# Second edge stage of a two-layer graph network: steps written out, exponentials' transposition and scans placed between long products

### What does this kernel compute?

```python
x = x + _L0_gnn_ref(_layernorm(x), edge_index, edge_weight, edge_attr_64, ...)
x = x + _L0_ffn_ref(_layernorm(x)[None], ...)[0]        # 8 experts, 2 per token
x = x + _L1_gnn_ref(_layernorm(x), src, dst, W_qkv, b_qkv, W_out, b_out)
x = x + _L1_ffn_ref(_layernorm(x)[None], ...)[0]

def _L1_gnn_ref(h, src, dst, W_qkv, b_qkv, W_out, b_out):
    qkv = (h @ W_qkv + b_qkv).reshape(n, 3, H, DH)
    q, k, v = qkv[:, 0], qkv[:, 1], qkv[:, 2]
    score = jnp.einsum('ehd,ehd->eh', q[dst], k[src]) * SCALE
    mx = jax.ops.segment_max(score, dst, num_segments=n)
    ex = jnp.exp(score - mx[dst])
    denom = jax.ops.segment_sum(ex, dst, num_segments=n)
    attn = ex / denom[dst]
    msg = attn[:, :, None] * v[src]
    h_new = jax.ops.segment_sum(msg, dst, num_segments=n)
    h_out = jnp.transpose(h_new, (0, 2, 1)).reshape(n, DIM)
    return (h_out + h) @ W_out + b_out
```

### Which lines change?

The loop of 20 steps becomes one of 100, which with 110 groups is never entered: all steps are written out. On TensorE, the transposition of the exponentials moves from the end of the second step of a chunk into the middle of the third step's query product, and `grow` right behind that product. On ScalarE, the copy of the exponentials moves to the start of the third step, and the exponentials themselves behind the copy of `spread`. On VectorE, in the third step the product with the keys goes ahead of the messages and of the rescaling; the first scan and the product `mine` go ahead of the product with the keys, with what depends on them behind it; and the copy of `carried` moves to the last step of the chunk before.

```diff
--- before.py
+++ after.py
@@ -303,9 +303,10 @@
     end = (kind.COUNT - before) // size
     for r in range(-before, size):
         step(lambda ahead: kind(0, r + ahead))
-    with eng.Fori(1, end) as it:
-        for q in range(size):
-            step(lambda ahead: kind(it, q + ahead))
+    if end > 1:
+        with eng.Fori(1, end) as it:
+            for q in range(size):
+                step(lambda ahead: kind(it, q + ahead))
     for r in range(size * end, kind.COUNT + after + 1):
         step(lambda ahead: kind(0, r + ahead))
 
@@ -1646,7 +1647,7 @@
 class Edges:
 
 
-    COUNT, UNROLL, RING, CHUNK = NIG, 20, 10, CH // IG
+    COUNT, UNROLL, RING, CHUNK = NIG, 100, 10, CH // IG
 
     def __init__(self, it, q):
         self.n = it * self.UNROLL + q
@@ -1687,7 +1688,7 @@
 
     nc = c.nc
     R, DM, ROW, LAG = Edges.RING, D + H, 2 * D + H, 6
-    CHAIN = 7
+    CHAIN = 4
     with ExitStack() as s:
         idx = c.sb("a_idx", [P, R, IG], I32, s)
         rows = c.sb("a_rows", [P, R * IG, ROW], F32, s)
@@ -1715,8 +1716,8 @@
         s_rows = [c.sem(f"a_rows{p}") for p in range(R)]
         names = ("idx", "hot", "hotT", "spread", "q", "prod", "score", "msg", "agg", "acc", "dgate", "agate", "apart")
         s_idx, s_hot, s_ht, s_sp, s_q, s_pr, s_sc, s_msg, s_agg, s_acc, s_dg, s_ag, s_ap = (c.sem("a_" + n) for n in names)
-        names = ("scT", "chain", "ends", "tails", "scans", "carries", "diff", "fall", "exp", "factor", "first", "grow", "exT", "ex", "rescaled", "next", "new")
-        s_sT, s_v, s_en, s_tl, s_cs, s_ca, s_df, s_fl, s_exp, s_f, s_fi, s_gr, s_xT, s_ex, s_rs, s_next, s_new = (c.sem("a_" + n) for n in names)
+        names = ("scT", "chain", "ends", "tails", "scans", "carries", "diff", "fall", "exp", "factor", "first", "grow", "exT", "ex", "rescaled", "next", "new", "run", "mine", "carriedkept")
+        s_sT, s_v, s_en, s_tl, s_cs, s_ca, s_df, s_fl, s_exp, s_f, s_fi, s_gr, s_xT, s_ex, s_rs, s_next, s_new, s_run, s_mine, s_kept = (c.sem("a_" + n) for n in names)
         four = lambda g: slice(g.slot * IG, (g.slot + 1) * IG)
         with nc.Block() as block:
             @block.sync
@@ -1745,30 +1746,13 @@
                 act.preload_act_table_set("natural_log_exp_and_others")
 
                 def step(at):
-                    g = at(4)
-                    if real(g):
-                        need(act, s_ag, (s_rows[g.slot], g.turn * 64))
-                        nc.scalar.copy(idx[:, g.slot, :], c.src_i[:, bass.ds(g.n * IG, IG)]).then_inc(s_idx, 1)
-                    g = at(3)
-                    if real(g):
-                        need(act, s_ag, (s_agg, g.n - R + 1), (s_hot, g.n))
-                        for j in range(IG):
-                            nc.scalar.activation(apart[:, j, :], c.iota_n[:, :], ACT.Abs, bias=c.dst_rel[:, bass.ds(g.n * IG + j, 1)], scale=-1.0).then_inc(s_ap, 1)
-                        need(act, s_ag, (s_ap, (g.n + 1) * IG))
-                        nc.scalar.activation(hot[:, four(g), :], apart[:, :, :], ACT.Relu, bias=1.0, scale=-1.0).then_inc(s_hot, 1)
                     i = at(0)
-                    if i.place == 1 and closed(i.chunk - 1):
+                    if i.place == 2 and closed(i.chunk - 1):
                         ch = i.chunk - 1
-                        need(act, s_ag, (s_df, ch + 1), (s_xT, ch))
-                        nc.scalar.activation(exT[:, :], diff[:, :], ACT.Exp, scale=SCALE).then_inc(s_exp, 1)
-                        need(act, s_ag, (s_fl, ch + 1), (s_fi, 2 * ch))
-                        nc.scalar.activation(factor[:, :], fall[:, :], ACT.Exp, scale=SCALE).then_inc(s_f, 1)
                         need(act, s_ag, (s_xT, ch + 1))
                         t = 0
                         while t < CH // IG:
-                            at_slot = at(t - 1 - CH // IG)
+                            at_slot = at(t - 2 - CH // IG)
                             k = 1
                             while t + k < CH // IG and at_slot.slot + k < R:
                                 k += 1
@@ -1778,16 +1762,35 @@
                                                       exs[:, t * IG * H:(t + k) * IG * H].rearrange("p (t h) -> p t h", h=H))
                             t += k
                         last.then_inc(s_ex, 1)
+                    g = at(4)
+                    if real(g):
+                        need(act, s_ag, (s_rows[g.slot], g.turn * 64))
+                        nc.scalar.copy(idx[:, g.slot, :], c.src_i[:, bass.ds(g.n * IG, IG)]).then_inc(s_idx, 1)
+                    g = at(3)
+                    if real(g):
+                        need(act, s_ag, (s_agg, g.n - R + 1), (s_hot, g.n))
+                        for j in range(IG):
+                            nc.scalar.activation(apart[:, j, :], c.iota_n[:, :], ACT.Abs, bias=c.dst_rel[:, bass.ds(g.n * IG + j, 1)], scale=-1.0).then_inc(s_ap, 1)
+                        need(act, s_ag, (s_ap, (g.n + 1) * IG))
+                        nc.scalar.activation(hot[:, four(g), :], apart[:, :, :], ACT.Relu, bias=1.0, scale=-1.0).then_inc(s_hot, 1)
+                    h = at(2)
+                    if real(h):
+                        need(act, s_ag, (s_ht, h.n + 1), (s_q, h.n - 1))
+                        nc.scalar.copy(spread[:, h.pair, :, :].rearrange("p a n -> p (a n)"), hT[:, :]).then_inc(s_sp, 1)
+                    if i.place == 1 and closed(i.chunk - 1):
+                        ch = i.chunk - 1
+                        need(act, s_ag, (s_df, ch + 1), (s_xT, ch))
+                        nc.scalar.activation(exT[:, :], diff[:, :], ACT.Exp, scale=SCALE).then_inc(s_exp, 1)
+                        need(act, s_ag, (s_fl, ch + 1), (s_fi, 2 * ch))
+                        nc.scalar.activation(factor[:, :], fall[:, :], ACT.Exp, scale=SCALE).then_inc(s_f, 1)
                     if i.place == 2 and closed(i.chunk):
 
                         need(act, s_ag, (s_df, i.chunk), (s_cs, 2 * i.chunk))
                         nc.scalar.copy(new[:, :], c.new[:, bass.ds(i.chunk, 1), :].rearrange("p a n -> p (a n)")).then_inc(s_new, 1)
                         nc.scalar.copy(passes[:, :, :], c.passes[:, :, bass.ds(i.chunk, 1), :].rearrange("p w a t -> p w (a t)")).then_inc(s_new, 1)
-                    h = at(2)
-                    if real(h):
-                        need(act, s_ag, (s_ht, h.n + 1), (s_q, h.n - 1))
-                        nc.scalar.copy(spread[:, h.pair, :, :].rearrange("p a n -> p (a n)"), hT[:, :]).then_inc(s_sp, 1)
                 rounds(act, step, 4, LAG + 1, Edges)
 
             @block.tensor
@@ -1813,8 +1816,18 @@
                         wins = both >> 1, (both + 1) >> 1
                         need(pe, None, (s_sp, g.n + 1), (s_pr, g.n - 1), own=True)
                         for j in range(IG):
+                            if j == CT and i.place == 2 and closed(ch):
+                                pe.wait_ge(s_exp, ch + 1)
+                                tr(exs, exT[:, :], c.ident[:, :]).then_inc(s_xT, 1)
                             last = mm(qp[g.pair][:, j * D:(j + 1) * D], spread[:, g.pair, j, :], window(c.q, wins[j // CT]), start=True, stop=True)
                         last.then_inc(s_q, 1)
+                    if i.place == 2 and closed(ch):
+                        if not real(g):
+                            pe.wait_ge(s_exp, ch + 1)
+                            tr(exs, exT[:, :], c.ident[:, :]).then_inc(s_xT, 1)
+                        need(pe, None, (s_fi, 2 * ch + 2), (s_ex, ch + 1), own=True)
+                        mm(grow, first[:, :], diag[:, :], start=True, stop=True).then_inc(s_gr, 1)
                     m = at(-LAG)
                     if real(m):
                         moved = ahead.take(i.step, "sums", m.n) & 1
@@ -1843,14 +1856,6 @@
 
                         need(pe, None, (s_en, ch + 1), own=True)
                         mm(tails, c.rows_of_head[:, :], ends[:, :, :].rearrange("p a t -> p (a t)"), start=True, stop=True).then_inc(s_tl, 1)
-                    if i.place == 1 and closed(ch):
-                        need(pe, None, (s_exp, ch + 1), own=True)
-                        tr(exs, exT[:, :], c.ident[:, :]).then_inc(s_xT, 1)
-                    if i.place == 1 and closed(ch):
-                        need(pe, None, (s_fi, 2 * ch + 2), (s_ex, ch + 1), own=True)
-                        mm(grow, first[:, :], diag[:, :], start=True, stop=True).then_inc(s_gr, 1)
                 pe.wait_ge(s_none, 1)
                 rounds(pe, step, 4, LAG + 1, Edges)
 
@@ -1873,23 +1878,26 @@
                         need(dve, s_dg, (s_v, ch * CHAIN + count[0]))
                     return link
 
-                def step(at):
-                    i = at(0)
-                    ch = i.chunk - 1
-                    a = at(-LAG - 1)
-                    if real(a):
-                        w = ahead.take(i.step, "sums", a.n)
-                        need(dve, s_dg, (s_agg, a.n + 1), (s_acc, a.n), *([(s_rs, 2 * a.chunk + 2)] if a.place == 0 else []))
```

(87 more changed lines are left out.)

### What does the profiler show before the change?

One profiled execution on the slowest core, in us unless ns is written; L12 is line 12 of the kernel. 1 busy time (PEld: TensorE's weight loads), 2 busy tenths in 40 slices (PEclk: granted clock), 3 DMA queues, 4 the chain that ended last, 5 costly groups with the idle time before them and its releaser, 6 DMA issues. The chain is left out here.

```text
span 2168.5 us, 42934 instructions
## 1 busy us (share of the span) xinstructions
PE 1775.5 (82%) x10388; PEld 1548.7 (71%) x10389; DVE 1534.9 (71%) x2788; ACT 1070.4 (49%) x2353; POOL 1146.4 (53%) x1169
## 2 busy tenths in 40 slices
PE   4699999999999989639946778888888888866278
PEld 3499999999999978629935556666666666645267
DVE  5388888888888836525546578888888788847722
ACT  1677777777777736314401254444444454316133
POOL 0376666666666501644425377776667677512112
PEclk7799999999999989769977899999999999978579
DMA  3443333333333212134306476666556666423310
GB/s 100 131 122 106 106 107 108 104 107 106 106 107 104 82 49 76 68 132 121 117 27 207 153 199 190 186 184 174 169 167 176 173 175 176 134 63 127 121 40 31
DMA packets 132542, 267.46 MB, mean 123 GB/s; under 512 B 24030, under 2 KB 75888, under 8 KB 132407
## 3 DMA queue, kind: packets, MB, share of 16 engines
q0 software_dynamic: 63456, 191.61, 30.4%
q1 hardware_dynamic: 68534, 73.21, 11.0%
q10 hardware_dynamic: 416, 1.18, 0.1%
HBM read 225.34 MB, written 42.50 MB: 124 GB/s over the span
## 5 line engine op out<-in xcount | busy, mean ns | idle before, releaser
L318 POOL DMA_INDIRECT e_rows<-h_table,e_idx x440 | 453.7, 1031 | 213.8 <-issue 106.9
L1739 POOL DMA_INDIRECT a_rows<-kv_table,a_idx x440 | 460.9, 1047 | 184.9 <-issue 144.3
L1816 PE MATMUL a_q<-q,a_spread 128*128 x880 | 246.2, 429 | 9.7 <-ACT a_spread L1790 5.9
L618 PE MATMUL e_w<-w2h,e_hidl 128*128 128x256 f32 x880 | 247.7, 304 | 2.9 <-DVE e_msg L703 2.9
L588 PE MATMUL e_agg<-e_msg,e_hot 128*128 128x256 f32 x880 | 246.1, 402 | 0.0
L1840 PE MATMUL a_agg<-a_rows,x 128*128 128x264 f32 x880 | 226.8, 403 | 0.0
L619 PE MATMUL e_w<-w2l,e_hidh 128*128 128x256 f32 x880 | 226.4, 280 | 0.0
L1816 PEld LDWEIGHTS a_q<-q,a_spread 128*128 128x128 f32 x880 | 177.3, 209 | 42.0 <-issue 13.0
L703 DVE TENSOR_TENSOR e_msg<-e_w,e_rows 128x1024 f32<-128x1024 f32 x110 | 134.7, 1225 | 93.4 <-PE e_w L622 91.8
L1758 ACT ACTIVATE a_apart<-iota_n,dst_rel 128x128 f32<-128x128 f32 x440 | 140.8, 392 | 107.3 <-PE a_agg L1840 106.8
L1840 PEld LDWEIGHTS a_agg<-a_rows,x 128*128 128x128 f32 x880 | 169.9, 202 | 25.0
(11 more groups left out here) (454 smaller groups left out, 4218.2 us busy)
## 6 DMA issues: line engine op xcount, KB each, us to landing
e_ea<-in_eaT SPq DMA_DIRECT2D x220, 64.0 KB
m_rows<-expert_rows SPq DMA_DIRECT2D x32, 272.0 KB, 2.8
e_rows<-h_table,e_idx POOLq DMA_INDIRECT x440
a_rows<-kv_table,a_idx POOLq DMA_INDIRECT x440, 3.7
q_ab<-expert_out SPq DMA_DIRECT2D x50, 128.0 KB, 3.3
kv_table<-q_kv SPq DMA_DIRECT2D x25, 256.0 KB, 2.2
u_stage<-in_m_w SPq DMA_DIRECT2D x16, 256.0 KB
x<-in_x SPq DMA_DIRECT2D x1, 3200.0 KB, 13.5
```

The costliest lines, as they stand in the source:

```text
L318: c.nc.gpsimd.indirect_dma_start(out=rows[:, g.slot8, j, :], out_offset=None, in_=table, in_offset=bass.IndirectOffsetOnAxis(ap=idx[:, g.s ...
L618: mm(w, hidl[:, g.slot, cols[k]], w2h[:, k, :], start=(k == 0), stop=False)
L1739: nc.gpsimd.indirect_dma_start(out=rows[:, g.slot * IG + j, 0:2 * D], out_offset=None, in_=c.kv_dram, in_offset=bass.IndirectOffsetOnAxis( ...
L1816: last = mm(qp[g.pair][:, j * D:(j + 1) * D], spread[:, g.pair, j, :], window(c.q, wins[j // CT]), start=True, stop=True)
```

### How long did it take before?

| | |
|---|---|
| median of 3 runs | 2173.61 us |
| profiled execution, its own time | 2170.23 us |
| its span | 2168.5 us |
| PE busy | 1775.5 us (82%) |
| DVE busy | 1534.9 us (71%) |
| ACT busy | 1070.4 us (49%) |
| POOL busy | 1146.4 us (53%) |
| granted TensorE clock, mean | 0.899 |

### Did it help?

Run time went down by 1.8%.

The changed kernel takes 2136.03 us (median of 4, 2134.41 to 2140.43), the one before 2174.45 us beside it (median of 4, 2172.92 to 2179.19): 38.4 us less, a ratio of 0.9823 with a 95% interval of 0.9801 to 0.9844.

The account below looks back on a forecast made before the run. VectorE's chain, held up once per chunk by TensorE, was taken to bound the edge stage, with GpSimd close. Chunks about 43 us plus loop about 10 make 53, counted as 50: 2123 us, 2100 to 2150 (8 in 10).

Parts of the forecast that it names:

- The chunks: Second layer's edge stage: a chunk of four groups goes from 23.80 to 22.2 us, over 27 chunks about 43 us.
- The loop, about 10 us: Edge stage: writing out the loop removes the stop at each turn, most of 11.3 us put down to "issue".
- VectorE's wait for TensorE in the fourth step would go: Fourth group of each chunk: VectorE's hold-up by TensorE's accumulation, 1.7 us per chunk, should go with the moves.
- the new wait: Third group of a chunk: the accumulation now needs two long products of VectorE before it; no separate size given.
- The way to the other side: TensorE idles before third group's accumulation, stays slow through fourth; straight-line stops; chunk over 24 us, kernel about 2185; slower 0.05.
- Two or three scan gaps of 0.15 us: VectorE's edge-stage chain: two or three gaps of about 0.15 us between dependent scans go under long products.
- GpSimd's floor of 21.6 us per chunk: Edge stage: 16 gathers of 1.05 us with 0.30 us between them allow little less than about 21.6 us per chunk.

### Why was the prediction right in its time and wrong in its mechanism?

The 110 groups of edges are taken in chunks of four steps, one group each; "the first step" is that of a chunk. In each step VectorE weights a group's values (the messages), multiplies another's keys with queries, reduces them to scores and adds what TensorE accumulated from the messages to `sums`. "The stage" is the time from the first to the last of these additions: 654.4 us before, 617.8 us after.

**The main cause of the outcome** is VectorE's new order of the small scans, with the written-out steps second. With the scans alone put back into the changed kernel the stage took 643.0 us in place of 617.8: they are worth 25 us of the 36.6. Writing the steps out, alone, took it from 654.4 to 644.0 us: 10 us. Most was expected of moving the exponentials' transposition and `grow` (the rescaling of a segment that crosses a chunk's border) on TensorE and ScalarE. Added to the written-out kernel these moves did take the stage from 644.0 to 610.2 us; but the change also turned round two products of VectorE in the third step, and that alone took it back to 643.0 us. So in the changed kernel the moves are worth nothing that stands clear of noise: with them alone put back the stage took 619.3 us and the kernel 2136.89 us, against 617.8 and 2136.03 us with them.

**The time.** Forecast were 2123 us in a range of 2100 to 2150 us; measured were 2136.03 us. Of the 50 us counted 38.4 us came. The chunks were to give 43 us and gave 26 in the stage, the loop 10 us and gave 10. That the time fell inside the range was luck in part: the wait that was to go stayed, and the scans gave 25 us where two or three gaps of 0.15 us over 27 chunks make 8 to 12. With the scans at that size the kernel would have taken some 2150 us, by an estimate from these figures.

**The loop, about 10 us.** Right: the kernel with its steps written out and nothing else took 10.8 us less than the one before by the medians, 8 us by the ratio. Code in a straight line did not stop as often as the turns had: stops of VectorE for which the profile shows no cause came to 14.0 us of the stage before and 0.7 us in the written-out kernel.

**VectorE's wait for TensorE in the fourth step would go.** This is the step that failed. It was 42.9 us over 26 chunks before and 46.3 us after. The prediction said that TensorE was late because it had sat waiting for the exponentials and for `grow`, and that was right by itself: with the moves made, the steps written out and VectorE's order left as it was, the wait fell to 0.6 us, the third step from 6.75 to 4.65 us, and the kernel to 2127.54 us. But the change also set the product with the keys ahead of the messages in the third step, and the accumulation needs the messages. With that order added to the moves and nothing else the wait was 53.4 us and the stage 643.0 us. It now starts two long products after the addition, not one, so that VectorE waits 0.99 us even in the best chunks (third step 5.48 us). TensorE meanwhile stands idle for about 1.0 and 0.8 us, and in 14 of 26 chunks the wait is 2.0 us or more; where such a chunk was looked at closely, the granted clock fell to 0.50 and the accumulation took 3.26 us in place of 1.94. With products of zeros in those two holes the granted clock stayed at 1.00 where it had been 0.96 in the mean, all but two of the waits of 2.0 us or more went, and the waits came to 29.0 us: some 17 of the 46.3 us were the lower clock's, the rest the order's. The prediction named the new wait but counted too little for it. The way to the other side that it named, TensorE idle before the accumulation of the third step and slow after it, came about in part; the chunks took 22.7 us, not over 24, and where it was looked at the clock was back at 1.00 in the fourth step.

That TensorE's clock is given by how busy it has lately been is also what the Trainium skill says (TensorE: Matmul & The Clock Gate, "What's actually happening"); the run with zeros agrees, with a clock of 1.00 against 0.96.

**Two or three scan gaps of 0.15 us.** The right place, too small a size: 0.62 us in the median first step and 0.25 us in the median second. With the scans put back these two steps took 19 us more over the 25 chunks that were compared; the third steps took 8.6 us more, since the wait for TensorE was longer too (53.4 against 46.3 us), which makes up most of the rest. The first scan and what followed it were 0.56 us apart and are 0.33 us apart; from the reduction to the scan of `carried` were 1.42 us and are 1.14 us, since the copy between them is gone. These savings come through because VectorE waits for almost nobody in those steps; each is on its chain. Why the third step's wait changes with the scans is not shown.

```profile
1673.59 0.41 DVE L1912 TENSOR_TENSOR_SCAN a_run<-a_new,a_misc 128x128 f32<-128x128 f32 x1
...
1674.15 0.42 DVE L1913 TENSOR_TENSOR_SCAN a_peak<-a_new,a_run 128x128 f32<-128x128 f32 x1
...
1674.87 1.22 DVE L1928 TENSOR_REDUCE a_sc<-a_rows 128x32 f32<-128x1024 f32 x1
...
1676.29 0.23 DVE L1935 TENSOR_TENSOR_SCAN carried<-a_passes,carried,a_misc 8x16 f32<-8x16 f32 x1
```

```profile
1669.46 0.41 DVE L1930 TENSOR_TENSOR_SCAN a_run<-a_new,a_misc 128x128 f32<-128x128 f32 x1
...
1669.79 1.20 DVE L1897 TENSOR_TENSOR a_rows<-a_q,a_rows 128x1024 f32<-128x1024 f32 x1
...
1671.61 1.22 DVE L1956 TENSOR_REDUCE a_sc<-a_rows 128x32 f32<-128x1024 f32 x1
...
1672.75 0.23 DVE L1961 TENSOR_TENSOR_SCAN carried<-a_passes,carried,a_misc 8x16 f32<-8x16 f32 x1
```

These are the first step of one chunk in the timeline of the kernel before, and of one in that of the changed kernel.

**GpSimd's floor of 21.6 us per chunk.** Too low: its gathers take longer in a faster stage, 1.11 us in the mean in place of 1.05, and 16 of them with 0.30 us between them make 22.6 us. It does not set the changed kernel, whose chunks take 22.67 us: with 12 gathers per chunk it took 2140.0 us. But it lies so near that putting the messages first again in the third step, which cut the wait to 3.4 us, brought nothing (2134.44 us), and doing the same with 12 gathers per chunk took it to 2087.84 us, 46 us less. Two limits stand at almost the same height here, TensorE's late accumulation and the gathers, and each hides what is won at the other. The moves brought nothing at the end for the first of the two: with the third step's new order the waits came to 46.3 us with the moves and to 47.4 us without.

### What carries over to other kernels?

When a wait is said to go, ask of every other line of the diff whether it puts back what the wait was for: here the engine was freed, and the order of its supplier was changed in the same breath. Judge a change of several parts by taking each out of the end state as well as by adding it to the start; for the moves the two answers differed here by some 32 us, since one added them before, and the other took them out after, the edit that undid them. A swap of two instructions deserves a run of its own: this one cost 33 us. And before a limit is removed, work out the next one from rows, with the mean duration that it will have once everything runs faster.

### What did the runs show of the hardware?

A gather issued by GpSimd took 0.95 us alone, but one that began just before or during VectorE's product of two tiles that both lie in SBUF (the messages) lasted until about 0.8 us past the product's end, as here in the changed kernel:

```profile
1679.69 0.95 POOL L1740 DMA_INDIRECT a_rows<-kv_table,a_idx  x1 [0.30 <-issue]
...
1680.94 2.25 POOL L1740 DMA_INDIRECT a_rows<-kv_table,a_idx  x1 [0.30 <-issue]
...
1681.17 1.20 DVE L1888 TENSOR_TENSOR a_rows<-a_rows 128x1024 f32<-128x1024 f32 x1
...
1683.51 0.95 POOL L1740 DMA_INDIRECT a_rows<-kv_table,a_idx  x1 [0.30 <-issue]
```

Of 404 such gathers in the changed kernel 101 took over 1.0 us, and all but one of them overlapped this product. A gather that had begun 0.4 us or more ahead of the product took 0.95 us at most. The product with the keys, which reads `a_q` from PSUM, ran beside gathers of 0.95 us. The Trainium skill says that VectorE and GpSimd lock a shared pair of SBUF ports against each other for a whole instruction, also where VectorE's has two inputs in SBUF and GpSimd's reads SBUF (SBUF — State Buffer, "SBUF: two separate sides"). The trace agrees in that the gather waits, with 2.25 us against 0.95, but not in that either holds the other for a whole instruction: the gathers that had begun earlier were not held, and VectorE's products took 1.20 to 1.26 us throughout. No run here took the product away to test it.

TensorE's clock fell after two holes of about 1 us each in one chunk and not in the next, with the same holes: in the changed kernel the accumulation of the third step took 1.94 us in some chunks and over 3 us in others. What tells the two apart is left open.
